# Edge attributes in the rows of the message buffer, and one product per tile for both sums

### Which function is being tuned?

```python
def _gatv2(x, Wl, bl, Wr, br, att, bias, src, dst, heads, outc, concat):
    xl = (x @ Wl + bl).reshape(n, heads, outc)
    e_feat = leaky_relu(xl[src] + (x @ Wr + br).reshape(n, heads, outc)[dst], 0.2)
    logits = einsum('ehc,hc->eh', e_feat, att)
    m = segment_max(logits, dst, num_segments=n)
    a = exp(logits - m[dst])
    a = a / segment_sum(a, dst, num_segments=n)[dst]
    out = segment_sum(xl[src] * a[:, :, None], dst, num_segments=n)
    ...
# three of these, each with layernorm and relu; x = layernorm(x + h)
sums = segment_sum(edge_attr, col, num_segments=n)      # col = dst
cnt = segment_sum(ones, col, num_segments=n)
e_aggr = sums / maximum(cnt, 1.0)
h = concatenate([x, e_aggr, u[batch]], axis=1) @ W1 + b1
# batch norm, relu, @ W2 + b2; x = layernorm(x + h)
```

### What does the change do?

The rows of `msg` grow from 137 to 233 columns, and the attributes are loaded straight into the last 96 of each row, with a stride. In the first layer one product per tile with 233 columns replaces the product of 96 and the one of 137, and the product of ones and zeros that opened the accumulation goes. The attributes have one buffer instead of two. Its three parts (12, 8 and 6 tiles) are loaded for the next item once the sums of groups 2, 4 and 6 are done. Some tiles that only other phases use are laid over each other.

```diff
-EA_CUTS = {3: range(0, 9), 4: range(9, 18), 5: range(18, TILES)}
+EA_GROUPS = (range(0, 3), range(3, 5), range(5, NG))
+EA_CUTS = [range(GROUPS[g[0]][0], GROUPS[g[-1]][-1] + 1) for g in EA_GROUPS]
...
-        ea = sb("ea", [P, 2, TILES, D_EDGE])
+        ea_flat = sb("node_space", [P, 2 * TILES * D_EDGE])
...
-        msg = sb("msg", [P, TILES, MSG])
+        msg = sb("msg", [P, TILES, MSG + D_EDGE])
...
-            def load_attributes(ch, q, tiles):
+            def load_attributes(ch, tiles):
                 a, b = tiles[0], tiles[-1] + 1
-                sp.dma_start(ea[:, q, a:b, :].rearrange("p t f -> p (t f)"),
-                             edge_attr[bass.ds(ch, 1), :, a * D_EDGE:b * D_EDGE].rearrange("a p n -> (a p) n")).then_inc(ea_loaded[q], 16)
+                sp.dma_start(msg[:, a:b, MSG:MSG + D_EDGE],
+                             edge_attr[bass.ds(ch, 1), :, a * D_EDGE:b * D_EDGE].rearrange("a p (t f) -> (a p) t f", f=D_EDGE)).then_inc(ea_loaded, 16)
+
+            def next_attributes(k):
+                ch = chunk(k + 1)
+                sp.sem_inc(spacer, 1)
+                for m, tiles in enumerate(EA_CUTS):
+                    if m < len(EA_CUTS) - 1:
+                        sp.wait_ge(ea_read, k * (len(EA_CUTS) - 1) + (m + 1))
+                    else:
+                        sp.wait_ge(agg_done, k + 1)
+                    load_attributes(ch, tiles)
...
-                        ch = chunk(k + 2)
-                        for m, tiles in enumerate(EA_CUTS.values()):
-                            sp.wait_ge(ea_read, k * len(EA_CUTS) + (m + 1))
-                            load_attributes(ch, q, tiles)
+                        next_attributes(k)
...
-                    def attribute_sums(tiles):
-                        q, v, use = closes
-                        if tiles[0] == 0:
-                            pe.matmul(sums_ps, ones[:, :], zeros[:, :], start=True, stop=False)
-                            pe.wait_ge(ea_loaded[q], use * (16 * len(EA_CUTS)))
-                            pe.wait_ge(onehot_done[NG - 1], v * 2)
-                            pe.wait_ge(runs_done, v)
-                        for t in tiles:
-                            last = pe.matmul(ea_ps, S[:, q, t, :], ea[:, q, t, :], start=False, stop=False)
-                        last.then_inc(ea_read, 1)
-
                     def sums(g):
                         q, v, use = closes
+                        if g == 0 and stage == 0:
+                            pe.wait_ge(ea_loaded, v * (16 * len(EA_CUTS)))
                         pe.wait_ge(onehot_done[g], v * 2)
                         pe.wait_ge(msg_done[g], v + 2)
+                        to, width = (sums_ps, MSG + D_EDGE) if stage == 0 else (agg_ps, MSG)
                         for t in GROUPS[g]:
-                            last = pe.matmul(agg_ps, S[:, q, t, :], msg[:, t, :], start=t == 0 and stage > 0, stop=t == TILES - 1)
+                            last = pe.matmul(to, S[:, q, t, :], msg[:, t, 0:width], start=t == 0, stop=t == TILES - 1)
                         if g == NG - 1:
                             last.then_inc(agg_done, 1)
+                        elif stage == 0 and any(g == m[-1] for m in EA_GROUPS):
+                            last.then_inc(ea_read, 1)
...
-                        if closes and stage == 0 and g in EA_CUTS:
-                            attribute_sums(EA_CUTS[g])
```

More of the change, by code:

```diff
@@ L171, in gnn_program @@
         xl_g = sb("xl_g", [P, 2, TILES, XW])
-        ea = sb("ea", [P, 2, TILES, D_EDGE])
+        ea_flat = sb("node_space", [P, 2 * TILES * D_EDGE])
         st_old = sb("st_old", [P, 2, ROW])
         st_new = sb("st_new", [P, 2, ROW])
-        dst_all = sb("dst_all", [P, 2, CHUNK], I16)
+        item_space = sb("item_space", [P, 2 * CHUNK])
+        dst_all = item_space[:, CHUNK:2 * CHUNK].bitcast(I16).rearrange("p (a e) -> p a e", a=2)
         neg_p = sb("neg_p", [P, 1])
@@ L181, in gnn_program @@
         S = sb("S", [P, 2, TILES, P])
-        ST = sb("ST", [P, TILES, P])
+        ST = item_space[:, 0:CHUNK].rearrange("p (t n) -> p t n", n=P)
         z = sb("z", [P, 2, 4, XW])
@@ L219, in gnn_program @@
         xl_flat = xl_g[:, :, :, :].rearrange("p a t f -> p (a t f)")
-        ea_flat = ea[:, :, :, :].rearrange("p a t f -> p (a t f)")
         msg_flat = msg[:, :, :].rearrange("p t n -> p (t n)")
@@ L265, in gnn_program @@
         t_new = sb("t_new", [P, ROW_L])
-        hid_1 = sb("hid_1", [P, N_PAD])[:, :]
+        hid_1 = item_space[:, 0:N_PAD]
         x1 = s_flat[:, 0:ROUNDS * NB * F].rearrange("p (j f) -> p j f", f=F)
@@ L313, in gnn_program @@
         item_loaded = sems("item_loaded", 2)
-        ea_loaded = sems("ea_loaded", 2)
+        ea_loaded = sem("ea_loaded")
         ea_read = sem("ea_read")
@@ L598, in _ @@
                     load_window(windows[q], q, stage)
-                    if first:
-                        ch = chunk(q)
-                        for tiles in EA_CUTS.values():
-                            load_attributes(ch, q, tiles)
+                if first:
+                    ch = chunk(0)
+                    for tiles in EA_CUTS:
+                        load_attributes(ch, tiles)
                 sp.dma_start(st_old[:, 0, 0:ROW if first else ROW_L], state[stage][bass.ds(windows[0], P), :]).then_inc(state_loaded[0], 16)
@@ L641, in _ @@
                         store_turned(k - 1, stage, before)
+                    if first and q == 0:
+                        next_attributes(k)
                     sp.wait_ge(item_done, before + k + 1)
```

### What did one profiled run look like?

One profiled execution on the slowest core, in us unless ns is written; L12 is line 12 of the kernel. 1 busy time (PEld: TensorE's weight loads), 2 busy tenths in 40 slices (PEclk: granted clock), 3 DMA queues, 4 the chain that ended last, 5 costly groups with the idle time before them and its releaser, 6 DMA issues.

```text
span 8489.9 us, 109176 instructions
## 1 busy us (share of the span) xinstructions
PE 4879.8 (57%) x24176; PEld 4286.7 (50%) x24176; DVE 5222.4 (62%) x16308; ACT 4307.0 (51%) x10681; POOL 4740.8 (56%) x4843
## 2 busy tenths in 40 slices
PE   4666666666666655555555555545555555544446
PEld 3565656565656544444444444444444444444444
DVE  5555565656565656766666667655555555555556
ACT  3444444444454545555555555545555555555546
POOL 3555555555555545666666666656666666666640
PEclk7666666666666666766767767666666666666666
DMA  5333333333333322322322323222222222222221
GB/s 147 94 100 91 96 97 97 97 96 97 96 98 95 98 67 74 79 76 76 77 75 77 82 77 78 76 66 72 77 71 71 72 72 72 76 73 72 72 61 50
DMA packets 460163, 697.83 MB, mean 82 GB/s; under 512 B 140781, under 2 KB 330019, under 8 KB 460101
## 3 DMA queue, kind: packets, MB, share of 16 engines
q0 software_dynamic: 154752, 327.15, 16.9%
q1 hardware_dynamic: 305349, 370.00, 14.2%
HBM read 638.95 MB, written 57.76 MB: 82 GB/s over the span
## 4 chain that ended last, share of the span: by engine, by line
PE 33%; issue 27%; DVE 22%; another core or an unknown queue 7%; ACT 6%; POOL 3%; DMA 2%; SPq 0%; DVEq 0%; ACTq 0%; POOLq 0%
PE PS L791 14%; PE PS L763 10%; PE PS L783 6%; DVE z L1186 3%; POOL xl_g L706 3%; DVE am L1193 3%; DVE msg L1285 2%; ACT distT L931 2%; ACT ST L936 2%; DVE relu_logit L1202 1%; ACT dist L906 1%; PE PS L749 1%; DMA xl_g<-xl_tab,edges 1%; DVE relu_logit L1205 1%
## 5 line engine op out<-in xcount | busy, mean ns | idle before, releaser
L706 POOL DMA_INDIRECT xl_g<-xl_tab,edges x4836 | 4740.0, 980 | 3485.8 <-DVE z L1186 1689.1
L763 PE MATMUL PS<-xr_w,ST 128*128 128x132 f32 x9672 | 2054.2, 373 | 2160.7 <-issue 1278.8
L763 PEld LDWEIGHTS PS<-xr_w,ST 128*128 128x128 f32 x9672 | 1778.9, 269 | 2455.4 <-issue 1735.2
L791 PE MATMUL PS<-msg,S 128*128 128x137 f32 x9672 | 1829.7, 352 | 936.8 <-issue 648.7
L791 PEld LDWEIGHTS PS<-msg,S 128*128 128x128 f32 x9672 | 1710.6, 257 | 1017.6 <-issue 1012.0
L1186 DVE TENSOR_TENSOR z<-PS,xl_g 128x528 f32<-128x528 f32 x1302 | 856.6, 658 | 1428.1 <-DMA xl_g<-xl_tab,edges 823.2
L906 ACT ACTIVATE dist<-node_row,neg_dst 128x128 f32<-128x128 f32 x4836 | 1534.5, 386 | 0.0
L931 ACT ACTIVATE distT<-dst_all,neg_node 128x512 f32<-128x512 int16 x1302 | 884.0, 679 | 1029.7 <-DVE neg_dst L1179 725.5
L909 ACT ACTIVATE S<-dist 128x512 f32<-128x512 f32 x1302 | 780.4, 599 | 839.9 <-remote 625.2
L1193 DVE SCALAR_TENSOR_TENSOR am<-z,att_relu 128x512 f32<-128x512 f32 x1302 | 860.8, 661 | 115.0 <-remote 94.1
L936 ACT ACTIVATE ST<-distT 128x512 f32<-128x512 f32 x1302 | 780.0, 599 | 42.6 <-ACT distT L931 1.4
(11 more groups left out here) (220 smaller groups left out, 3691.4 us busy)
## 6 DMA issues: line engine op xcount, KB each, us to landing
dst_all<-dst_short SPq DMA_DIRECT2D x186, 832.0 KB
xl_g<-xl_tab,edges POOLq DMA_INDIRECT x4836
ea<-edge_attr SPq DMA_DIRECT2D x124, 432.0 KB
ea<-edge_attr SPq DMA_DIRECT2D x62, 384.0 KB
xr_w<-xr_tab SPq DMA_DIRECT2D x186, 66.0 KB
dst_r<-dst_rows SPq DMA_DIRECT2D x186, 64.0 KB
node_row<-node_id SPq DMA_DIRECT2D x186, 64.0 KB
state<-t_new SPq DMA_DIRECT2D x126, 68.0 KB
```

Of the source, the lines that this page charges most:

```text
L706: pool.indirect_dma_start(xl_g[:, q, t, :], None, xl_tab[stage][:, :], bass.IndirectOffsetOnAxis(idx[:, q, t:t + 1], 0))\
L763: last = pe.matmul(zp[(q + g) % 3][:, n, :], ST[:, t, :], xr_w[:, q, :], start=True, stop=True)
L791: last = pe.matmul(agg_ps, S[:, q, t, :], msg[:, t, :], start=t == 0 and stage > 0, stop=t == TILES - 1)
```

### What were the times without the change?

| what | value |
|---|---|
| time, median of 3 runs | 8522.77 us (8516.57 to 8523.01) |
| the profiled execution | 8491.84 us, span 8489.9 us |
| busy over the span | PE 57%, VectorE 62%, GpSimd 56%, ScalarE 51% |
| L783, attribute products, all 3224 passes | 628.6 us busy, 366 ns of one |
| L791, message products, all 9672 passes | 1829.7 us busy, 352 ns of one |
| L1294 `some`, 186 of them | starts from 194.1 to 8249.4 us |
| from 500 to 3000 us: `some` waits for L791 | 360.3 us in 41 waits |
| from 500 to 3000 us: L1186 `z` waits for gathers | 187.6 us in 108 waits |
| an item outside the first layer, (8249.4 - 194.1 - 62 x 47.2) / 124 | 41.4 us |

### What did the forecast say?

The prediction took TensorE's queued products to bound the first layer, with at most 360 us to gain. 2.8 us an item kept, less 0.3 us for gathers, gave 62 x 2.5 = 155 us, so 8368 us; range 8230 to 8540.

### What happened to the run time?

The kernel now needs 3.4% less time.

| | before | after |
|---|---|---|
| time, median | 8522.89 us | 8234.83 us |
| range | 8516.57 to 8528.51 | 8232.77 to 8237.08 |
| ratio, 95% interval | | 0.9656 (0.9644 to 0.9669) |
| an item of the first layer | 47.1 us | 42.4 us |
| an item of the second / third layer | 41.0 / 40.7 us | 41.4 / 40.7 us |

The kernel is 288 us faster, 3.4%. The items are measured from one start of `some` to the next (61 intervals in each layer). Only the first layer got faster, by 61 x 4.65 = 284 us, which answers nearly the whole gain of 288. In this pair of traces the second layer took 0.3 us an item longer after, 19 us in all, and the third was the same; so the two profiled executions, 8491.8 and 8234.8 us, lie 257 us apart. From one layer to the next some 99 us pass instead of an item's 41. The 41.4 us an item of the table before spread these over the items; without them it is 41.0 and 40.7.

The account below looks back on a forecast made before the run.

Parts of the forecast that it names:

- TensorE's queue at the end of an item bounds the first layer: First layer: `some` starts 10.0 us after VectorE's last message, TensorE still working off attribute and message products queued behind each other.
- with fused products the sums end 5 to 7 us closer to the last message: End of a first-layer item: only 12 fused passes, 2.5 us, stay behind the last message instead of 10 us.
- a narrow product is nearly as dear as a wide one: TensorE passes: 96 columns take 120 ns, 137 take 124; 233 columns take about 211 ns, against 244 for the pair.
- only 2.8 us an item were taken as kept: First-layer gain taken as kept: 1.7 us saved over 52 passes, 2.8 us with the zero product.
- The order of the products: First-layer sums: attribute products no longer queued behind the last message, so the sums can end 5 to 7 us earlier.
- 0.3 us for gathers held up by pieces of 384 B: DMA queue, first layer: 3328 small attribute pieces an item make gathers come later by perhaps 0.3 us.
- the strongest case against a gain: Small pieces hold up gathers by 4 us an item, 1.2 us more than saved: about 8595 us; chance of slower 0.19.
- other limits take over near 41.4 us: First-layer item: once the sums end earlier, the loop's other limits, gathers and one-hots, take over near 41.4 us.

### Why was the prediction right in its direction and too small?

The main cause is the fusing itself: 52 passes of TensorE an item where there were 104. With two products a tile again, and the rows, the loads, the buffer and the order of the change kept, the kernel took 1.0021 of the kernel before; with only the zero product left out of that, 1.0015. The changed kernel is at 0.9656. So the gain of 3.4% is what fusing 25 of 26 tiles brings. How it comes about is seen in the traces in part: after the last message TensorE has 20 passes of the sums to do instead of 66, and from there to `some` pass 5.1 us instead of 11.1.

- **Right: TensorE's queue at the end of an item bounds the first layer.** The profile before showed `some` starting 10 us after the last message, behind queued products. After, the gap is 4.4 us in a like item, and in the mean of 51 items the sums end 42.7 us after the merge (`some`) of the item before, not 46.6.
- **Right in the main: with fused products the sums end 5 to 7 us closer to the last message.** The time between them fell by 6.0 us, though the prediction had 12 passes, 2.5 us, left there, and it is 20 passes and 5.1 us: TensorE has to wait for the fourth and fifth message (3.88 us idle in one item), and starts the rest at the lower clock (0.50 of full speed). The last message itself is made 1.4 us later in the item (37.7 against 36.3), and what is left is the gain of 4.65 us.
- **Right in kind: a narrow product is nearly as dear as a wide one.** Before, a pass of 96 columns took 120 ns and one of 137 columns 124 ns at the higher clock. After, 16 passes of 233 columns take 3.32 us, 207 ns each with the last one's tail; 211 was forecast. The Trainium skill, page TensorE: Matmul & The Clock Gate, section LDWEIGHTS (loading the stationary operand), says that a weight load's time goes by the columns of the weights (by its formula 128 of them are an estimated 107 ns). The trace fits it: each pass loads 128 columns of `S` anew, and passes of 96 columns start 112 ns apart, passes of 137 columns 116 ns. That the weight load is what holds them there was not tested.
- **Wrong, and the step that made the forecast too small: of the 5 to 7 us by which the sums can end earlier, only 2.8 us an item were taken as kept.** That less 0.3 us for the loads, times 62, was the forecast of 155 us. Kept were 4.65 us. The 2.8 is TensorE's own time saved, 1.7 us of passes at the higher clock and 1.1 us of zero product. The second part is worth nothing: with the zero product put back into the fused kernel the ratio was 0.9643, the same, as TensorE waits for messages after it. The first part was too small. From start to start in the traces, a pair takes 228 ns and a fused pass 197 at the higher clock, 443 and 388 at the lower, so 52 passes save 1.6 us at the one and 2.9 us at the other. And 46% of the passes ran at the lower clock before, but 35% after: at the clocks that they got, the passes of an item took 16.8 us before and 13.7 after, 3.2 us less (estimates from counts and medians, 500 to 2700 us). The rest is no pass's own time; see below.
- **The order of the products is worth nothing.** The prediction put most weight on attribute products no longer standing between the last message and the end. With each attribute product moved next to its message product in the kernel before, the time was 1.0019; 65 passes then still started after the last message. The passes left there fell to 20 only where all were fused; with half the tiles split it was 33 or 42, and the gain was nearly gone.
- **Not seen: 0.3 us for gathers held up by pieces of 384 B; wrong: the strongest case against a gain, that they hold them up by 4 us an item.** With 23 of 26 tiles not loaded at all the ratio was 0.9651 (0.9628 to 0.9675), which leaves room for some 0.3 us an item, not for 4. VectorE's waits for gathers did not grow in the changed kernel either: 166.9 us before and 148.9 after, from 500 to 2700 us. The Trainium skill, page DMA: Bandwidth & Descriptors, section Specifications, asks for at least 512 B for line rate. The queue shows such packets as cheap enough here: packets of 587 B on average took 33.5 ns, where 1508 B took 79, and the DMA engines' busy share rose only from 0.36 to 0.42.
- **Right: other limits take over near 41.4 us.** With the 96 columns left out of 25 tiles as well, the kernel reached 0.9618 and an item 41.8 us. The 41.4 itself held the changes of layer, 99 us each; an item of the later layers took 41.0 and 40.7 us.

**What stays open.** The passes' own time is not all of the gain. The kernel with two products and no zero product ran 32% of its passes at the lower clock, so its passes took only an estimated 1.8 us an item more than the fused ones, but its item took 4.8 us more. In the mean its last pass of the sums ended 2.8 us later (45.5 against 42.7), and `some` followed 2.0 us after it instead of 0.1. With only tiles 12 to 25 split, the last pass ended 0.8 us later (43.5 against 42.7), as 28 more passes should, but `some` followed 3.7 us after it, and 278 us came back. With only tiles 1 to 11 split 240 us came back. Yet 6 extra passes late in the item, which split nothing, cost 88 us, just their own 1.44 us an item.

So a split costs more than its own time: passes halt, or the signal that the sums are finished comes late. Late signals are not made by the split, as the changed kernel has more of them than the one before; what differs is whether they meet the end of the sums. The traces say when they come, but not why. In all eleven of them, every signal (the update of a semaphore by an instruction of TensorE, VectorE or ScalarE) that came 1 to 9 us after its instruction's end belongs to an instruction that ended while GpSimd was in a run of gathers, at most 2 us apart, or within 2 us after the run: 674 of 674 in the kernel before, 775 of 775 with tiles 12 to 25 split, 1324 of 1324 in the changed kernel (51 items each). About half of all signals fall outside the runs before, a quarter after, and none of those was late. A late `some` starts 1.6 to 1.8 us after the end of a run's last gather, in the kernel before and with tiles 12 to 25 split. But most signals within a run are in time, also that of the sums' end at 44.1 us with the 6 extra passes. No run changed the gathers, so it is not shown that they are the cause, nor what decides which signals come late.

### What carries over to other kernels?

Where two products share their stationary operand and both moving operands have few columns, lay the moving operands side by side and make one product: here a pass of 96 columns cost nearly as much as one of 137 (120 and 124 ns), and one of 233 less than the two together (207). Read first whether the engine's queue is what the consumer waits for at the end of the stage; here work put ahead of one of its own waits was free, and such work behind the last wait cost its full length (1.14 us ahead: nothing; 1.44 us behind: 1.42 us an item). When the gain in such a loop is larger than the passes' own time, measure the lag between the last pass and its consumer, and see what the other engines do in it, before explaining the gain.

### What did the runs show of the hardware that was not expected?

- Single passes of TensorE for which the profile shows no wait came some 2 us apart for about 4 to 5 us in the items read of the kernels with two products. In the changed kernel the same stretch of an item is an idle one.
- Signals came 1 to 9 us late only around GpSimd's runs of gathers (674 of 4990 signals before, all of them there, though 2511 of the 4990 fall outside), and VectorE's `some`, where late, started 1.58 to 1.70 us after a run's last gather in 49 items of the kernel with tiles 12 to 25 split.
- ScalarE's wait for its own last result before the one-hot (L909 before, L911 after) takes 0.03 us in the median, but over 1 us in 75 of 326 cases before and in 98 of 361 after (500 to 2700 us), and these take 3.1 and 3.3 us in the mean. It is there with and without the change.
- A split of half the tiles, in either half, costs about as much as a split of all (240 and 278 us of some 300): the costs of the parts do not add up in this loop.
